# One unbroken stretch of sixteen rows' matmuls per group, in an attention-pooling kernel on eight Trainium2 cores

## The chip, the cores and the metric

One Trainium2 chip, all 8 cores, each with 64 of the 512 batch rows. Nothing is exchanged between cores. The time is that of the slowest core in microseconds (us), measured on the device.

## The reference

For each of 512 rows there are 200 tokens x of 128 features, one candidate vector c of 128 features and a mask of 200 bits. In float32:

```
h       = [x, c, x*c] @ W1 + b1          # 200 x 384 by 384 x 128
h       = h if h >= 0 else a*h
score   = h @ W2 + b2                    # one number per token
weights = softmax(score where mask, else -inf)   # over the 200 tokens
y       = sum over tokens of weights * x         # 128 numbers per row
```

## The kernel before

**The algebra.** Split W1 in three blocks of 128 rows: W1a for x, W1b for c, W1c for x*c. For a row, x @ W1a + (x*c) @ W1c is x @ (W1a + diag(c) W1c), so each row gets a matrix of its own, `w_eff`, and one 128x128 by 128x200 matmul; the rest, c @ W1b + b1, is a bias per row. The leaky part is split as well: a*h is linear, and its share of the score is a dot product of x with a vector per row (`x_weights`) and a constant per row. What is left is a dot product of relu(h) with (1-a) W2 (`relu_weights`).

**The groups.** A core's 64 rows are 16 quads of 4 rows. Quads are handled in five groups of 4, 4, 4, 3 and 1 quads (`GROUP_QUADS`). The first three groups (48 rows) finish by "spreading", the last two (16 rows) by "turning".

**The engines.** Each engine has its own instruction list, written out by hand, and runs it in order; semaphores tie them together. Only the order of the lists sets the order of the work.

- TensorE. `hidden(quad)` (line 488 does the matmuls): 4 rows' matmuls of x by `w_eff`, in pairs of rows, into three PSUM banks used in turn; a pair waits for the relu of the pair that used its bank. `x_dots(k, quads)` (line 530) and `relu_dots(k, quads)` (line 540): the score dot products of group k, 4 rows at a time on four quarters of the array, with 12 columns of weights each, all accumulated in one bank `s_bank`. `x_dots` waits until VectorE has read the scores of the group before; `relu_dots` waits for the relus and releases `scores_ready`. `spread_half(half)` (line 562): for 8 rows (half of a group), 8 bf16 matmuls that copy each row's 200 softmax numerators and their total to all 128 partitions, in `w_banks`. It waits for `parts_ready` of its group, for the totals of the half before to be read, and, quadrant by quadrant, for `weights_used`, the weighted sums of the half before. `turn(k)` (line 575) and `turned_sums(k)` (line 593) do the same job for the last two groups by matmul: the numerators are transposed, VectorE copies them to SBUF (`turned`), and matmuls by token-major x sum over the tokens.
- ScalarE. `relus(quad)` (line 295) reads the hidden bank and writes `relu`. `exps_of(k)` (lines 308, 312) waits for the maximum of group k. It stands behind the relus of group k in the list, but `exps_of(3)` stands ahead of `relus(15)`.
- VectorE. Builds 6 of the 16 quads of `w_eff` early on. Then per group: `mask_and_max(k)` (line 369) adds the mask to the scores and takes the maximum, waiting for `scores_ready`; `cut(k)` (lines 377, 380) splits the numerators in three bf16 parts for the spread and releases `parts_ready`; per half, `invert_totals(half)` (line 387), a reciprocal of the totals, waits for the spread and `weighted_sums(half, quadrants)` (line 399) does 8 multiply-and-sum instructions of a spread row by x, and releases `weights_used` after each quadrant's two. At the end `copy_turned(k)` (line 407), `invert` (line 412), the product y (line 464) and `scale_rows` (line 418).
- GpSimd. Builds the other 10 quads of `w_eff` (lines 245, 249) and the mask rows (lines 235, 240). It waits for `parts_ready` of group 0 ahead of quad 9, of group 1 ahead of the mask rows of block 2 and of group 2 ahead of quad 15, the last.
- SP issues the DMAs of x in 12 chunks (1, 1, 2, 2, 2, 4, 4, 4, 4, 8, 16 and 16 rows), the mask, the token-major x of the last 16 rows, and at the end the store of y and of the two turned groups.

`HALVES` lists the halves of the three spread groups: half 2k and half 2k+1 belong to group k. The prediction calls them S0 to S5.

**The order on TensorE before.** Group 0's four quads with its dots; then for k = 1 and 2: two quads of group k, the first half of group k-1, two more quads, the second half, then the dots of group k; then the tail of the diff below. On VectorE, for each k: maximum and cut of group k, then its two halves; the maximum of group 3 comes between the halves of group 2.

Of the kernel before, what the change touches and what calls it, by code (L numbers as in the profile page):

```python
# [10 lines left out]
QUAD = P // QUADRANT  # L11
# [10 lines left out]
SPREAD_GROUPS = 3  # L22
# [54 lines left out]
def build(nc, x_in, x_tok_in, first_in, second_in, w2_row_in, mask_in, out, out_turned):  # L77
# [3 lines left out]
    with ExitStack() as ctx:  # L81
# [51 lines left out]
        def of(name):  # L133
            for tile, at in ((first, FIRST_AT), (second, SECOND_AT)):
                if name in at:
                    return tile[:, at[name]]

        def upper_halves(words):

            return words.bitcast(bf16).rearrange("p (t h) -> p t h", h=2)[:, :, 1]  # L140

        def row_of(k, r, g):
            return (GROUP_START[k] + r) * QUAD + g
# [4 lines left out]
        def block_of(k):  # L148
            return GROUP_START[k] // PLACES
# [200 lines left out]
        def _(dve):  # L350
            def build_w(quad):
                for row in range(quad * QUAD, (quad + 1) * QUAD):
                    nc.vector.scalar_tensor_tensor(w_eff[:, row, :], of("w1c"), of("cand")[:, row:row + 1], w1a_ps,  # L353
                                                   ALU.mult, ALU.add).then_inc(built, 1)
# [9 lines left out]
            def mask_and_max(k):  # L364
                dve.wait_ge(mask_ready, block_of(k) + 1)
                dve.wait_ge(scores_ready, k + 1)
                if k >= 2:
                    dve.wait_ge(exp_ready, k - 1)
                nc.vector.tensor_tensor_reduce(neg_score[:, k % 2, :], s_bank[:, 0:TOKENS],  # L369
                                               mask_add[:, block_of(k), :],  # L370
                                               scale=-1.0, scalar=-LEAST_MAX, op0=ALU.add, op1=ALU.min,
                                               accum_out=neg_max[:, k % 2:k % 2 + 1]).then_inc(max_ready, 1)

            def cut(k):
                whole, kept = exps[:, k % 2, :], parts[:, k % 2, :]
                dve.wait_ge(exp_ready, k + 1)
                nc.vector.scalar_tensor_tensor(less[:, :], upper_halves(whole), of("less_high"), whole, ALU.mult,  # L377
                                               ALU.add).then_inc(less_ready, 1)
                dve.wait_ge(less_ready, k + 1)
                nc.vector.scalar_tensor_tensor(kept, upper_halves(less[:, :]), of("less_middle"), less[:, :], ALU.mult,  # L380
                                               ALU.add).then_inc(parts_ready, 1)
# [8 lines left out]
            def spread_places():  # L390
                return w_banks[:, :, 0:HALF * W_HALF].rearrange("p g (r t) -> p r g t", t=W_HALF)

            def weighted_sums(half, quadrants=range(QUAD)):
                k, start = HALVES[half]
                places = spread_places()
                for g in quadrants:
                    for r in range(HALF):
                        row = row_of(k, start + r, g)
                        done = nc.vector.tensor_tensor_reduce(  # L399
                            product[:, r * QUAD + g, :], places[:, r, g, 0:TOKENS], x[:, row, :], scale=1.0, scalar=0.0,  # L400
                            op0=ALU.mult, op1=ALU.add, accum_out=weighted[:, row:row + 1])
                    done.then_inc(weights_used, 1)

            def copy_turned(k):
                n, at = GROUP_QUADS[k] * QUAD, row_of(k, 0, 0) - SPREAD_ROWS
                dve.wait_ge(turned_summed, k + 1 - SPREAD_GROUPS)
                nc.vector.tensor_copy(turned[:, :, at:at + n], turned_ps(k)[:, :, 0:n]).then_inc(turned_copied, 1)  # L407
# [40 lines left out]
            dve.wait_ge(const_summed, 1)  # L448
            nc.vector.tensor_scalar(row_const[:, :], const_ps, of("b2"), None, ALU.add).then_inc(const_ready, 1)  # L449
            build_w(12)  # L450
            for k in range(SPREAD_GROUPS):
                mask_and_max(k)
                cut(k)
                invert_totals(2 * k)
                weighted_sums(2 * k)
                if k == SPREAD_GROUPS - 1:
                    mask_and_max(k + 1)
                invert_totals(2 * k + 1)
                weighted_sums(2 * k + 1)
            copy_turned(3)  # L460
            mask_and_max(4)
            dve.wait_ge(weights_used, len(HALVES) * QUAD)
# [10 lines left out]
        def _(pe):  # L473
            def hidden(quad):
                for pair in range(quad * QUAD_PAIRS, (quad + 1) * QUAD_PAIRS):
                    if quad in POOL_QUADS:
                        pe.wait_ge(pool_built, POOL_QUADS.index(quad) + 1)
                    if pair >= EARLY_PAIRS + H_BANKS:
                        pe.wait_ge(relu_ready, pair - H_BANKS + 1)
                    elif pair >= EARLY_PAIRS:  # L480
                        pe.wait_ge(relu_ready, pair - EARLY_PAIRS + 1)
                    for i in range(PAIR):
                        row = pair * PAIR + i
                        if row in X_STARTS:
                            pe.wait_ge(x_loaded[X_STARTS.index(row)], 16)
                        if quad in DVE_QUADS:
                            pe.wait_ge(built, DVE_QUADS.index(quad) * QUAD + row % QUAD + 1)
                        done = nc.tensor.matmul(hidden_of(row), w_eff[:, row, :], x[:, row, :], start=True, stop=True)  # L488
                    done.then_inc(h_ready, 1)
                    if pair == 0:  # L490
                        row_of_w2()
                    if pair == BIAS_BEHIND_PAIR:
                        bias_of_rows()
# [39 lines left out]
            def relu_dots(k, quads):  # L533
                if k == 0:
                    pe.wait_ge(w2_placed, 1)
                last = GROUP_QUADS[k] - 1
                for r in quads:
                    pe.wait_ge(relu_ready, (GROUP_START[k] + r + 1) * QUAD_PAIRS)
                    for g in range(QUAD):
                        done = nc.tensor.matmul(scores(k, g), relu_dot_weights(place_of(k, r)),  # L540
                                                relu[:, row_of(k, r, g), :],
                                                start=False, stop=(r == last))
                if last in quads:
                    done.then_inc(scores_ready, 1)

            def spread_half(half):
                k, start = HALVES[half]
                pe.wait_ge(parts_ready, k + 1)
                if half == 0:
                    pe.wait_ge(relu_ready, EARLY_PAIRS)  # L550
                    pe.wait_ge(const_ready, 1)
                else:
                    pe.wait_ge(totals_read, half)
                weights = upper_halves(parts[:, k % 2, :])
                for r in range(HALF):
                    for g in range(QUAD):
                        if r == 0 and half >= 1:
                            pe.wait_ge(weights_used, (half - 1) * QUAD + g + 1)
                        if r == 0 and half == 0 and g == QUAD - 1:
                            pe.wait_ge(built, len(DVE_QUADS) * QUAD)  # L560
                        at = slice(QUADRANT * g, QUADRANT * g + USED)
                        done = nc.tensor.matmul(w_banks[:, g, r * W_HALF:(r + 1) * W_HALF],  # L562
                                                upper_halves(of("place"))[at, start + r:start + r + 1].to_broadcast(
                                                    [USED, P]), weights[at], start=True, stop=True)
                        done.then_inc(spread, 1)
# [44 lines left out]
            x_dots(0, range(2, 4))  # L610
            relu_dots(0, range(4))
            for k in range(1, SPREAD_GROUPS):
                hidden(4 * k)
                hidden(4 * k + 1)
                spread_half(2 * k - 2)
                hidden(4 * k + 2)
                hidden(4 * k + 3)
                spread_half(2 * k - 1)
                x_dots(k, range(4))
                relu_dots(k, range(4))  # L620
            hidden(12)
            hidden(13)
            spread_half(4)
            hidden(14)
            x_dots(3, range(3))
            relu_dots(3, range(3))
            spread_half(5)
            hidden(15)
            x_dots(4, range(1))
            turn(3)  # L630
            relu_dots(4, range(1))
# [62 lines left out]
```

## Time and profile before

| | us |
|---|---|
| median of 3 runs (52.33 to 52.38) | 52.36 |
| the profiled execution, as timed | 52.56 |
| its span on core 0, the slowest | 50.4 |
| spans of the eight cores | 49.9 to 50.4 |
| TensorE busy (matmuls) | 45.0 |
| VectorE busy | 31.0 |
| ScalarE busy | 26.6 |
| GpSimd busy | 27.5 |

The span runs from the first to the last instruction on one core; the timed value also has what lies around it. In a timeline, merged rows of TensorE overlap a little, since a matmul's start is recorded while the one before is still draining; differences from start to start are therefore used below. Each float32 matmul of 200 columns is recorded as two instructions, so four rows of `hidden` are x8, and 16 dots are x32.

### The profile page before, as it was taken

What the parts mean: (1) busy time and instruction counts of PE and PEld (TensorE: products, weight loads), DVE (VectorE), ACT (ScalarE), POOL (GpSimd) and SP (SyncE); (2) the same over time, 40 slices, a digit from 0 to 9 for tenths busy, and PEclk for the clock granted to TensorE, in tenths of its full rate; (3) what the DMA queues carried; (4) which work ended last, traced back from release to release, by engine and by line L of the source; (5) the groups of instructions that cost most, each with busy time, mean ns of one, the idle gap of its engine ahead of it and who ended that gap; (6) DMA issues with size and microseconds to landing.
All of it is one profiled execution on the core that took longest, in us unless ns stands there. A gap on an engine that the chain in (4) does not pass through costs nothing.

```text
span 50.4 us, 1496 instructions; the slowest of 8 cores (49.9 to 50.4 us)
## 1 busy us (share of the span) xinstructions
PE 45.0 (89%) x550; PEld 33.1 (66%) x550; DVE 31.0 (61%) x166; ACT 26.6 (53%) x78; POOL 27.5 (54%) x36
## 2 busy tenths in 40 slices
PE   2999619999999999999999999999999999999600
PEld 1335316859875996976679699566988657578300
DVE  3007909999994362967946099497436927975230
ACT  0381000399990499695019969800896903827200
POOL 5209809999439829999991899993069200000000
PEclk9999999999999999999999999999999999999999
DMA  0499799999999999999976888761000000000000
GB/s 0 81 283 132 167 313 293 288 312 319 282 388 355 310 338 345 294 382 315 302 189 183 235 204 224 214 159 54 0 0 0 0 0 0 13 0 8 12 5 2
DMA packets 2770, 8.83 MB, mean 175 GB/s; under 512 B 419, under 2 KB 1452, under 8 KB 2508
## 3 DMA queue, kind: packets, MB, share of 16 engines
q1 hardware_dynamic: 2474, 8.50, 57.3%
q10 hardware_dynamic: 290, 0.24, 2.1%
q8 instruction: 4, 0.07, 0.5%
q14 instruction: 2, 0.02, 0.2%
HBM read 8.71 MB, written 0.03 MB: 173 GB/s over the span
## 4 chain that ended last, share of the span: by engine, by line
PE 78%; DMA 12%; SPq 2%; DVE 1%; issue 1%
PE h_bank L488 41%; DMA x<-x_in 12%; PE s_bank L530 12%; PE s_bank L540 11%; PE w_banks L562 3%; PE w_banks L488 3%; SPq L218 2%; PE h_bank L593 2%; PE h_bank L575 2%; PE s_bank L593 1%; PE w_banks L593 1%; DVE y_turned L418 1%; PE w_banks L511 1%; DVE inv_turned L412 0%; DVE turned L407 0%
## 5 line engine op out<-in xcount | busy, mean ns | idle before, releaser
L488 PE MATMUL h_bank<-x,w_eff 128*128 128x200 f32 x120 | 23.1, 341 | 1.6 <-DMA x<-x_in 1.5
L488 PEld LDWEIGHTS h_bank<-x,w_eff 128*128 128x128 f32 x120 | 19.9, 190 | 4.2 <-issue 2.1
L295 ACT ACTIVATE relu<-h_bank,bias 128x200 f32<-128x200 f32 x60 | 20.4, 435 | 1.5 <-PE h_bank L488 1.4
L399 DVE CUSTOM_DVE_ANT_0 product<-w_banks,x 128x200 f32<-128x200 f32 x48 | 13.9, 355 | 0.0
L245 POOL TENSOR_TENSOR w_eff<-first 128x512 f32<-128x512 f32 x10 | 10.4, 1041 | 5.8 <-DVE parts L380 3.7
L249 POOL TENSOR_TENSOR w_eff<-w_eff,first 128x512 f32<-128x512 f32 x10 | 12.7, 1273 | 0.8
L353 DVE SCALAR_TENSOR_TENSOR w_eff<-first,w_banks 128x128 f32<-128x128 f32 x24 | 6.6, 337 | 2.7 <-ACT w_banks L326 2.7
L530 PE MATMUL s_bank<-x,x_weights 128*12 128x200 f32 x128 | 6.6, 334 | 0.0
L540 PE MATMUL s_bank<-relu,relu_weights 128*12 128x200 f32 x128 | 6.4, 333 | 0.0
L308 ACT ACTIVATE exps<-neg_score,neg_max 128x200 f32<-128x200 f32 x3 | 1.4, 463 | 7.7 <-DVE neg_max L369 7.7
L540 PEld LDWEIGHTS s_bank<-relu,relu_weights 128*12 128x12 f32 x128 | 3.6, 93 | 1.6
L387 DVE RECIPROCAL inv_total<-w_banks 128x8 f32<-128x8 f32 x6 | 1.2, 208 | 5.4 <-PE w_banks L562 5.4
L530 PEld LDWEIGHTS s_bank<-x,x_weights 128*12 128x12 f32 x128 | 3.1, 92 | 2.2 <-issue 1.1
L601 PE MATMUL h_bank<-zeros 128*128 128x512 bf16 x10 | 3.6, 537 | 0.9 <-DVE zeros L421 0.9
L399 DVE DVE_READ_ACCUMULATOR2_ANT weighted<- 128x1 f32 x48 | 4.0, 83 | 0.0
L369 DVE CUSTOM_DVE_ANT_0 neg_score<-s_bank,mask_add 128x200 f32<-128x200 f32 x5 | 1.8, 366 | 3.3 <-issue 2.0
L329 ACT ACTIVATE bias<-s_bank,second 128x64 f32<-128x64 f32 x1 | 0.3, 313 | 5.7 <-PE s_bank L503 5.7
L601 PEld LDWEIGHTS h_bank<-zeros 128*128 128x128 bf16 x10 | 1.2, 132 | 2.8 <-issue 1.7
L240 POOL TENSOR_SCALAR mask_add<-mask_low,row_const 128x200 f32<-128x200 f32 x4 | 1.7, 432 | 1.8 <-DVE row_const L449 1.5
L312 ACT ACTIVATE exps<-neg_score,neg_max 128x200 f32<-128x200 f32 x2 | 0.9, 462 | 3.1 <-DVE neg_max L369 3.1
L377 DVE SCALAR_TENSOR_TENSOR less<-exps,second 128x201 f32<-128x201 bf16 x3 | 1.3, 429 | 1.9 <-ACT exps L308 1.9
L326 ACT ACT_TABLE_LOAD x1 | 1.3, 1283 | 2.1 <-issue 2.1
(49 smaller groups left out, 28.5 us busy)
## 6 DMA issues: line engine op xcount, KB each, us to landing
x<-x_in SPq DMA_DIRECT2D x2, 1600.0 KB, 17.4
x_tok<-x_tok_in SPq DMA_DIRECT2D x2, 884.0 KB
x<-x_in SPq DMA_DIRECT2D x4, 400.0 KB, 8.2
x<-x_in SPq DMA_DIRECT2D x1, 800.0 KB, 10.5
x<-x_in SPq DMA_DIRECT2D x3, 200.0 KB, 6.2
x<-x_in SPq DMA_DIRECT2D x2, 100.0 KB, 2.7
first<-first_in ACTq DMA_DIRECT2D x1, 160.0 KB, 2.9
mask<-mask_in SPq DMA_DIRECT2D x1, 100.0 KB, 8.0
```

The lines of the kernel that those rows point to most:

```text
L240: nc.gpsimd.tensor_scalar(mask_add[:, j, :], mask_low[:, j, :], 1.0, row_const[:, j:j + 1], ALU.mult, ALU.add).then_inc(mask_ready, 1)
L245: nc.gpsimd.tensor_tensor(w_eff[:, rows, :], of("w1c").unsqueeze(1).to_broadcast([P, QUAD, H]), of("cand")[:, rows].unsqueeze(2).to_broadc ...
L249: nc.gpsimd.tensor_tensor(w_eff[:, rows, :], w_eff[:, rows, :], of("w1a").unsqueeze(1).to_broadcast([P, QUAD, H]), ALU.add).then_inc(pool_ ...
L295: done = nc.scalar.activation(relu[:, row, :], hidden_of(row), ACT.Relu, bias=bias[:, row:row + 1])
L353: nc.vector.scalar_tensor_tensor(w_eff[:, row, :], of("w1c"), of("cand")[:, row:row + 1], w1a_ps, ALU.mult, ALU.add).then_inc(built, 1)
L369: nc.vector.tensor_tensor_reduce(neg_score[:, k % 2, :], s_bank[:, 0:TOKENS], mask_add[:, block_of(k), :], scale=-1.0, scalar=-LEAST_MAX, ...
L399: done = nc.vector.tensor_tensor_reduce(product[:, r * QUAD + g, :], places[:, r, g, 0:TOKENS], x[:, row, :], scale=1.0, scalar=0.0, op0=A ...
L488: done = nc.tensor.matmul(hidden_of(row), w_eff[:, row, :], x[:, row, :], start=True, stop=True)
L530: nc.tensor.matmul(scores(k, g), dot_weights(row), x[:, row, :], start=(r == 0), stop=False)
L540: done = nc.tensor.matmul(scores(k, g), relu_dot_weights(place_of(k, r)), relu[:, row_of(k, r, g), :], start=False, stop=(r == last))
L593: done = nc.tensor.matmul(summed_ps(k, r)[QUADRANT * g:QUADRANT * (g + 1), :], turned[:, c, at:at + 1].to_broadcast([PART_TOKENS, QUADRANT ...
L601: nc.tensor.matmul(h_bank[0][:, :], zeros[:, 0:1].to_broadcast([P, P]), zeros[:, 0:1].to_broadcast([P, 512]), start=True, stop=True)
```

## The change

TensorE: in stages k = 1 and 2 the four quads of group k are issued without a break; the first half of group k-1 is spread behind them, and the second half behind the dots of group k. In the tail, quads 12 to 14 come without a break, then the half S4, the dots of group 3, quad 15, and then the half S5. VectorE: the maximum of the next group moves between the two halves of a group, and the cut of the next group goes into the middle of the second half's weighted sums. The work itself, its counts and its tiles are the same.

```diff
             build_w(12)
+            mask_and_max(0)
+            cut(0)
             for k in range(SPREAD_GROUPS):
-                mask_and_max(k)
-                cut(k)
                 invert_totals(2 * k)
                 weighted_sums(2 * k)
-                if k == SPREAD_GROUPS - 1:
-                    mask_and_max(k + 1)
+                mask_and_max(k + 1)
                 invert_totals(2 * k + 1)
-                weighted_sums(2 * k + 1)
+                weighted_sums(2 * k + 1, range(0, 2))
+                if k < SPREAD_GROUPS - 1:
+                    cut(k + 1)
+                weighted_sums(2 * k + 1, range(2, QUAD))
             copy_turned(3)
             mask_and_max(4)
...
             for k in range(1, SPREAD_GROUPS):
-                hidden(4 * k)
-                hidden(4 * k + 1)
+                for quad in range(4 * k, 4 * k + 4):
+                    hidden(quad)
                 spread_half(2 * k - 2)
-                hidden(4 * k + 2)
-                hidden(4 * k + 3)
-                spread_half(2 * k - 1)
                 x_dots(k, range(4))
                 relu_dots(k, range(4))
+                spread_half(2 * k - 1)
             hidden(12)
             hidden(13)
+            hidden(14)
             spread_half(4)
-            hidden(14)
             x_dots(3, range(3))
             relu_dots(3, range(3))
+            hidden(15)
             spread_half(5)
-            hidden(15)
             x_dots(4, range(1))
             turn(3)
             relu_dots(4, range(1))
```

## Rows read from the trace of the kernel before

**Rows 1.** The page: its first line, engines' busy shares, the last chain by engine.

```profile
span 50.4 us, 1496 instructions; the slowest of 8 cores (49.9 to 50.4 us)
...
PE 45.0 (89%) x550; PEld 33.1 (66%) x550; DVE 31.0 (61%) x166; ACT 26.6 (53%) x78; POOL 27.5 (54%) x36
...
PE 78%; DMA 12%; SPq 2%; DVE 1%; issue 1%
```

**Rows 2.** Timeline of TensorE, stage k = 1: start, duration, instructions.

```profile
16.38 2.97 PE L488 MATMUL h_bank<-x,w_eff 128*128 128x200 f32 x16
19.29 0.36 PE L562 MATMUL w_banks<-parts,second 12*128 12x201 bf16 x8
...
22.77 1.55 PE L530 MATMUL s_bank<-x,x_weights 128*12 128x200 f32 x32
24.14 1.54 PE L540 MATMUL s_bank<-relu,relu_weights 128*12 128x200 f32 x32
25.61 2.98 PE L488 MATMUL h_bank<-x,w_eff 128*128 128x200 f32 x16
```

**Rows 3.** Timeline of TensorE, the tail.

```profile
39.58 1.21 PE L530 MATMUL s_bank<-x,x_weights 128*12 128x200 f32 x24
40.60 1.20 PE L540 MATMUL s_bank<-relu,relu_weights 128*12 128x200 f32 x24
41.73 0.36 PE L562 MATMUL w_banks<-parts,second 12*128 12x201 bf16 x8
42.02 1.62 PE L488 MATMUL h_bank<-x,w_eff 128*128 128x200 f32 x8
43.57 0.53 PE L530 MATMUL s_bank<-x,x_weights 128*12 128x200 f32 x8
...
44.87 1.09 PE L593 MATMUL h_bank<-x_tok,turned 100*32 100x129 f32 x32
...
47.10 0.65 PE L593 MATMUL s_bank<-x_tok,turned 100*32 100x129 f32 x16 [0.26 <-DVE turned L407]
```

**Rows 4.** Timeline of VectorE.

```profile
19.82 0.21 DVE L387 RECIPROCAL inv_total<-w_banks 128x8 f32<-128x8 f32 x1 [1.31 <-PE w_banks L562]
...
22.19 0.08 DVE L399 DVE_READ_ACCUMULATOR2_ANT weighted<- 128x1 f32 x1
...
36.06 0.43 DVE L377 SCALAR_TENSOR_TENSOR less<-exps,second 128x201 f32<-128x201 bf16 x1 [0.62 <-ACT exps L308]
36.53 0.43 DVE L380 SCALAR_TENSOR_TENSOR parts<-less,second 128x201 f32<-128x201 bf16 x1
...
41.96 0.37 DVE L369 CUSTOM_DVE_ANT_0 neg_score<-s_bank,mask_add 128x200 f32<-128x200 f32 x1 [1.24 <-issue]
...
42.27 0.21 DVE L387 RECIPROCAL inv_total<-w_banks 128x8 f32<-128x8 f32 x1
...
44.64 0.18 DVE L407 COPY turned<-h_bank 100x24 f32<-100x24 f32 x1
```

**Rows 5.** Timeline of ScalarE.

```profile
26.73 2.64 ACT L295 ACTIVATE relu<-h_bank,bias 128x200 f32<-128x200 f32 x8
...
42.37 0.46 ACT L312 ACTIVATE exps<-neg_score,neg_max 128x200 f32<-128x200 f32 x1 [1.94 <-DVE neg_max L369]
```

**Rows 6.** Timeline of GpSimd, its last instruction.

```profile
38.15 1.27 POOL L249 TENSOR_TENSOR w_eff<-w_eff,first 128x512 f32<-128x512 f32 x1
```

**Rows 7.** Line 218, the DMAs of x: duration of an issue, issues, time to landing.

```profile
L218 SPq DMA_DIRECT2D x<-x_in x12: 384/432/1078, 0.7 to 7.7; - x12
...
DMA to landing us min/median/max: 2.7/7.9/19.8
```

**Rows 8.** Timeline of TensorE, behind its first long gap.

```profile
7.39 1.96 PE L488 MATMUL h_bank<-x,w_eff 128*128 128x200 f32 x8 [1.53 <-DMA x<-x_in]
```

**Rows 9.** Core 2 by stretch: us, busy PE, PEld, DVE, ACT, POOL, clock, DMA, GB/s.

```profile
47.00:48.00 1.00, 0.52 (x16) 0.25 (x12) 0.38 (x2) 0.00 (x0) 0.00 (x0) 1.00 0.00 0
...
48.50:49.00 0.50, 0.00 (x0) 0.00 (x0) 0.00 (x0) 0.00 (x0) 0.00 (x0) 0.73 0.00 0
```

## The prediction

> **What bounds the kernel now.** I read the page first, then the chain of waits, then TensorE's instructions in order of time, then VectorE's. The span is 50.4 us, TensorE is busy for 89% of it, and the chain that ended last runs through TensorE for 78% [rows 1]. From 16.38 us on, TensorE has no gap until 47.10-0.26 = 46.84: only the last row notes idle time [rows 2, 3]. So the order of work on TensorE sets the end, except in the tail, where VectorE runs level with it: the copy of the turned weights (line 407) starts at 44.64 us and takes 0.18, so it ends at 44.82, and the sums that need it (line 593) start at 44.87 [rows 3, 4]. That is the place to watch: one engine gaining there gains nothing if the other is late.
>
> I use these names: H is hidden(), four rows a call; S a spread_half(); X and R the x_dots() and relu_dots() of a group. The measurement can tell about 0.2% from no change, which is 0.1 us.
>
> **Prices, start to start on TensorE.** Two calls of H between other kinds (eight rows of x) take 19.29-16.38 = 2.91 us [rows 2]; one call takes 43.57-42.02 = 1.55 [rows 3]. The difference, 1.36, is four rows of H; what is left, 1.55-1.36 = 0.19, is paid once per unbroken run of H. S takes 42.02-41.73 = 0.29 [rows 3]. X with 16 dots takes 24.14-22.77 = 1.37 and R with 16 takes 25.61-24.14 = 1.47 [rows 2]; with 12 dots they take 1.02 and 1.13 [rows 3]. So four dots cost 0.34, and 0.11 is paid once when R is left. As a test of these prices, the old order from 16.38 to the last S: 44 rows of H at 0.34 = 14.96, six runs at 0.19 = 1.14, five S = 1.45, twice 2.84 and once 2.15 for X and R = 7.83; sum 25.38, and the trace has 41.73-16.38 = 25.35.
>
> **What the change does on TensorE.** Group stages k = 1 and 2 go from H H S H H S X R to H H H H S X R S. The first S waits for two more calls of H, the second moves behind R; two runs of H become one, so each stage is 0.19 shorter: 5.63+0.29+2.84+0.29 = 9.05 against 9.23 (16.38 to 25.61) [rows 2]. The tail goes from H H S H X R S H X to H H H S X R H S X. Laid out from 16.38: stage 1 ends at 25.43 (S1 starts at 25.14), stage 2 at 34.48 (S3 at 34.19), three calls of H (4.08+0.19) end at 38.75, S4 starts there, X at 39.04, R at 40.06, H15 at 41.19, and S5 starts at 42.74. Before, S5 started at 41.73 [rows 3]. Put as a difference: four more rows of H stand ahead of S5 (+1.36), and there are two runs fewer (-0.38), so S5 starts **0.98 us later**. All three runs that vanish are worth 0.57 to TensorE, so the last R would be left at 44.87-0.57 = 44.3.
>
> **Changes of kind, by the trace and by a rule.** The trace prices the entry into H at 0.19 and the exit from R at 0.11, and the new order drops only entries into H [rows 2, 3]. The Trainium skill, TensorEngine Tiling (Key Properties), says that changing the tiling mode drains TensorE. By that rule every change of kind counts, from R to S as well: 15 changes before S5 become 13. At 0.11 to 0.19 each, S5 would start 0.98 to 1.14 us later instead of 0.98. The sum stays with the rows.
>
> **What follows on VectorE.** From the start of an S to the reciprocal behind it takes 19.82-19.29 = 0.53 [rows 2, 4], at the last S 42.27-41.73 = 0.54 [rows 3, 4]. The reciprocal and eight weighted sums take 44.64-42.27 = 2.37 until the copy starts, the copy 0.18 [rows 4]. VectorE is in order, and the copy stands behind the sums of S5. In the new order: reciprocal at 42.74+0.54 = 43.28, copy 45.65 to 45.83, first turned sum at 45.88. TensorE meanwhile does X, turn and R of the last group; from 43.57 to 44.87 that is 1.30 [rows 3], so from 42.74+0.29 = 43.03 to 44.33, and then it has nothing for **1.5 us**. The turned sums start 45.88-44.87 = 1.01 later on these absolute numbers, 0.98 as a difference. I take 0.98, as the sum of the old order came out 0.03 long.
>
> Behind that nothing catches up: turned sums, turn, copy, the last sums (at 47.10 in the old trace, released by the copy [rows 3]), reciprocal, scaling and the DMA of the last result follow one another as before. The masked maximum of the last group (0.37 and an accumulator read) now runs right behind the copy, at 45.8, and its exp (0.46) [rows 5] ends at 46.8; the turn that needs it is due at about 47.3.
>
> **Waits that I cost at nothing, and their margins.**
> - S1 and S3 now stand behind the weighted sums of the half before. These end at 22.19+0.08 = 22.27, that is 2.98 behind the start of their S (19.29) [rows 2, 4]. The new S comes 0.29+2.84 = 3.13 behind. Margin 0.15 us for the last of four waits. If a weighted sum slowed by a tenth (0.24 us over eight), each would cost 0.1. The price is 0 to 0.2 for both; I take 0.
> - cut(1) and cut(2) now stand behind two quadrants of sums (four sums, 1.15 us), but the maximum ahead of them is also earlier. The maximum starts 0.23 behind the end of R (41.96 against 41.73) [rows 3, 4]; with its 0.45, the reciprocal's 0.13, 1.15 of sums and a cut of 0.47+0.43 [rows 4] this gives parts 2 at 27.9 and parts 3 at 37.0, where the old trace has the latter at 36.96. S2 wants them at 31.06, S4 at 38.75. The remaining two quadrants end at 38.1, 0.6 ahead of S4.
> - GpSimd waits for parts 3 and then builds the matrices of quad 15, which end at 38.15+1.27 = 39.42 in the old trace [rows 6]. H15 wants them at 41.19. Hidden; without that cover each tenth late would be a tenth.
> - ScalarE must keep up with 16 rows in one stretch. It does eight relus in 2.64 [rows 5], 0.33 a row, against TensorE's 0.34, and starts 26.73-25.61 = 1.12 behind the start of H [rows 2, 5]. Three banks give TensorE 2.2 us ahead of the first pair's release, which comes at 1.8. Zero. The maximum of group 3 is at 41.7 (old 41.96), so exp and the relus of quad 15 end at about 44.0, when the last R wants them at 43.95: up to 0.1, inside the 1.5 us that TensorE is idle.
> - x: H6 wants its rows 0.28 earlier, at 19.3. The issues are out by 7.7+0.4 and the slowest takes 19.8, landing by 27.9 [rows 7]; the last chunk is first wanted at 34.5. These rows don't time H6's own chunk; if it came just in time for the old order, its price would be those 0.28. As the median chunk takes 7.9 [rows 7] I take no wait.
> - SP and the DMA queues: the order of issues is unchanged; y's store is issued about 0.9 later and is in front of the others as before. On all of it 0 to 0.1.
>
> **The sum.** The profiled execution took 52.56 us, 2.16 more than its span. Plus 0.98 makes 53.54. The median of the runs is 0.20 below the profiled one, so the median becomes 52.36+0.98 = **53.3 us**. Range of this case: 53.1 (an entry into H worth 0.3 instead of 0.19) to 53.6 (0.2 of waits at S1 and S3).
>
> **Rivals.**
> 1. *TensorE stays the bound (the other side).* If the turned sums could start when the last R is left, the 0.57 of three drains would be gain: 51.8. It needs the copy at 44.3, with S5 starting at 42.74: 1.6 us for 0.54+2.37+0.18 = 3.1 us of work. The point at which it decides is S5 before 41.2. For it speaks that TensorE is 89% busy; against it the copy's 0.05 us of slack in the old trace. Only a much dearer entry into H, about 0.7 each, would bring it. 0.04.
> 2. *Both effects cancel.* Entries into H worth 0.6 instead of 0.19 would make 52.4. Nothing in the rows supports that. 0.03.
> 3. *The waits at S1 and S3 bind.* The margin is 0.15, and if the sums are slower beside X and R, or the release slower, both S stall by 0.2 to 0.3, and everything behind: 53.8. 0.10.
> 4. *The clock falls in the new gap.* On core 2, TensorE is busy for 0.52 us of the stretch from 47 to 48 and not behind it, and the mean granted clock in 48.50 to 49.00 is 0.73: in it the clock began to fall from full towards its half level of 1.2 GHz [rows 9]. But core 0's gap of 1.53 us ahead of 7.39 [rows 8] left the clock full in every slice of the page. The new gap is 1.5. From 45.88 on TensorE has about 2.6 us of work on the chain (47.75-44.87 less its one wait of 0.26) [rows 3]; at half clock throughout that is +2.6, and for a fall midway +1.3. That gives 53.3+1.3 = 54.6. The Trainium skill, TensorE: Matmul & The Clock Gate (Part 1), says that throttled is the default state and activity releases it, which points the same way. 0.10.
> 5. *The run price doesn't vanish* (the 0.19 comes with every eight rows, so the change doesn't save what it should): S5 is 1.36 later, 53.7. Against it, four rows and eight pay the same. 0.05.
>
> The forecast has the remaining 0.68. The range must leave out at most 2 in 10: 52.9 to 53.9 leaves out the rivals 1, 2 and 4 (0.17). Slower by over 0.2% hold the forecast and rivals 3 to 5, 0.93; faster 0.04, same 0.03.
>
> **What would show each step.** S5 (line 562) starts near 42.7; TensorE idles about 1.5 us ahead of line 593, released by VectorE's copy at line 407, near 45.8; the timeline of TensorE shows unbroken blocks x32 of line 488 (16 rows take 5.63, not 5.82); the chain of waits gets a piece of line 399 that it did not have. The prediction is wrong if TensorE's tail has no gap, if line 562 shows a wait for line 399, or if the granted clock after 45 us is under 1.

## The result, and the profile after

The changed kernel takes **55.00 us** (median of 4 runs, 54.95 to 55.02) against 52.37 of the kernel before, measured beside it: slower by a factor of 1.049 (95% interval 1.046 to 1.053). The forecast was 53.3, with 53.9 as the upper end. The direction was right, the time was 1.7 us off, and the case that came true is rival 4, which had 0.10. In some executions, of the old order and of the new, two to eight cores run at a granted clock of 0.81 for some 5 to 15 us in the middle of the kernel and the time is longer; the totals of e1 to e4 come from such executions, and are given but not compared.

The order of work did what was worked out. This is the timeline of TensorE on core 5, the slowest (start, duration, instructions, and in brackets the idle time ahead and what ended it):

```profile
16.02 5.68 PE L490 MATMUL h_bank<-x,w_eff 128*128 128x200 f32 x32
21.64 0.36 PE L564 MATMUL w_banks<-parts,second 12*128 12x201 bf16 x8
21.93 1.55 PE L532 MATMUL s_bank<-x,x_weights 128*12 128x200 f32 x32
23.29 1.54 PE L542 MATMUL s_bank<-relu,relu_weights 128*12 128x200 f32 x32
24.76 0.36 PE L564 MATMUL w_banks<-parts,second 12*128 12x201 bf16 x8
25.05 5.68 PE L490 MATMUL h_bank<-x,w_eff 128*128 128x200 f32 x32
...
42.34 0.36 PE L564 MATMUL w_banks<-parts,second 12*128 12x201 bf16 x8
42.62 0.53 PE L532 MATMUL s_bank<-x,x_weights 128*12 128x200 f32 x8
...
45.47 1.78 PE L595 MATMUL h_bank<-x_tok,turned 100*32 100x129 f32 x32 [1.40 <-DVE turned L407]
47.00 1.11 PE L595 MATMUL w_banks<-x_tok,turned 100*32 100x129 f32 x16
...
49.13 1.09 PE L595 MATMUL s_bank<-x_tok,turned 100*32 100x129 f32 x16 [0.26 <-DVE turned L407]
```

One stage, 16.02 to 25.05, takes 9.03 (forecast 9.05; 9.23 in [rows 2]). From 16.02 to the start of S5 it is 26.32, against 25.35 before: 0.97 more, where 0.98 was forecast. S5 to the first turned sum is 3.13, the same as 44.87-41.73 = 3.14 in [rows 3], and in it there is now a gap of 1.40 us, ended by VectorE's copy. Up to here the prediction holds to a few hundredths, but for the gap (1.5 forecast).

Then comes what the prediction held to be unlikely. From the first turned sum to the last group of them is 3.66 us here, 2.23 in [rows 3]; the block x32 takes 1.78 instead of 1.09. The stretches of the same core say why (us, busy PE, PEld, DVE, ACT, POOL, granted clock, DMA share, GB/s):

```profile
44.00:45.00 1.00, 0.07 (x4) 0.00 (x0) 1.00 (x9) 0.00 (x0) 0.00 (x0) 1.00 0.00 0
45.00:46.00 1.00, 0.53 (x16) 0.53 (x20) 0.82 (x8) 0.27 (x1) 0.00 (x0) 0.85 0.00 0
46.00:47.00 1.00, 1.00 (x24) 1.00 (x20) 0.17 (x1) 0.55 (x2) 0.00 (x0) 0.50 0.13 25
```

TensorE is idle through most of 44 to 45, and within the next microsecond its clock falls to the half level, 1.2 GHz, and stays there to the end of the span. The cores side by side show that this is what makes the slowest one slow (span, mean granted clock):

```profile
core 0: 50.7 us, clock 1.000
core 1: 50.9 us, clock 0.994
core 2: 50.9 us, clock 1.000
core 3: 51.7 us, clock 0.948
core 4: 51.4 us, clock 0.966
core 5: 52.9 us, clock 0.932
core 6: 51.5 us, clock 0.958
core 7: 50.8 us, clock 1.000
```

All eight have the gap of 1.39 to 1.41 us. The four that kept their clock through the last sums (0, 1, 2, 7) need 5.53 to 5.56 us from the first turned sum to the end of the span, as in the kernel before (5.53 to 5.59). The other four need 5.89, 6.13, 6.49 and 7.43, the more the earlier their clock fell: on core 5 about 0.2 us behind the first turned sum, on core 4 about 2.4 us behind it. Over the four timed executions, 23 of the 32 cores show a mean clock under 0.97, as those four do, and each execution has at least one near 0.93. The time is that of the slowest core, so nearly every execution pays nearly the full price.

### The profile page after: what moved, and what is told of

The parts are those of the page before. It is cut to its first block, busy times and chain, and to the rows that moved or that the text cites. A ratio compares the mean times of both kernels' runs of the same rounds, so it can differ in the third digit from the quotient of the medians.

```text
span 52.9 us, 1496 instructions; the slowest of 8 cores (50.7 to 52.9 us)
## 1 busy us (share of the span) xinstructions
PE 46.9 (89%) x550; PEld 34.8 (66%) x550; DVE 30.4 (57%) x166; ACT 26.9 (51%) x78; POOL 27.5 (52%) x36
## 4 chain that ended last, share of the span: by engine, by line
PE 74%; DMA 11%; DVE 6%; SPq 2%; issue 1%
PE h_bank L490 38%; DMA x<-x_in 11%; PE s_bank L532 11%; PE s_bank L542 10%; DVE product L399 4%; PE w_banks L564 4%; PE h_bank L595 3%; PE w_banks L490 3%; SPq L218 2%; PE s_bank L595 2%; PE w_banks L595 2%; PE h_bank L577 1%; DVE y_turned L418 1%; PE w_banks L513 1%; DVE turned L407 1%
## 5 line engine op out<-in xcount | busy, mean ns | idle before, releaser
L490 PE MATMUL h_bank<-x,w_eff 128*128 128x200 f32 x120 | 22.3, 338 | 0.7 <-DMA x<-x_in 0.5
L603 PE MATMUL h_bank<-zeros 128*128 128x512 bf16 x10 | 4.2, 603 | 0.9 <-DVE zeros L421 0.9
L595 PE MATMUL h_bank<-x_tok,turned 100*32 100x129 f32 x32 | 1.8, 394 | 1.4 <-DVE turned L407 1.4
L595 PEld LDWEIGHTS h_bank<-x_tok,turned 100*32 100x32 f32 x32 | 1.3, 150 | 1.8 <-DVE turned L407 1.8
```

Source lines behind the costliest of these rows:

```text
L595: done = nc.tensor.matmul(summed_ps(k, r)[QUADRANT * g:QUADRANT * (g + 1), :], turned[:, c, at:at + 1].to_broadcast([PART_TOKENS, QUADRANT ...
L603: nc.tensor.matmul(h_bank[0][:, :], zeros[:, 0:1].to_broadcast([P, P]), zeros[:, 0:1].to_broadcast([P, 512]), start=True, stop=True)
```

## The experiments

Two theories stood at the start: the order costs 1.0 us and the fallen clock the rest; or the slow last sums belong to the new order in some other way. The experiments e1 to e4 are read by their tails alone; e7, e9 and e11 are the kernels of e1, e2 and e3 once more. The kernel before was measured again beside each batch: 52.53 us beside e5 to e8, 52.34 beside e9 to e12.

**e1 and e7: fill the gap.** The edit, ahead of `turned_sums(3)` on TensorE:

```diff
             relu_dots(4, range(1))
+            for i in range(6):
+                nc.tensor.matmul(h_bank[1][:, :], zeros[:, 0:1].to_broadcast([P, P]),
+                                 zeros[:, 0:1].to_broadcast([P, 512]), start=True, stop=True)
             turned_sums(3)
```

> The changed kernel with six bf16 matmuls of zeros (128x512) put on TensorE between the last relu_dots and the first turned sum, so that the 1.4 us in which it waits for VectorE's copy are mostly filled (a warm-up matmul of this size starts 0.21 us behind the one before at full clock, so about 1.3 us). They write a bank that is free. Theory (the order costs 1.0 us, the fallen clock the rest): the clock stays full to the last sum and the time is 53.3 (53.1 to 53.5). Rival (the slow last sums come from something else, a port or the order of the instructions): still 54.9 to 55.1. Rival (the fill delays the sums): 53.6 to 54.

> The kernel of e1 once more. There all eight cores kept the full clock to the last sum and took 5.5 to 5.6 us from the first turned sum to the end, as in the kernel before, where four cores of the changed kernel took 5.9 to 7.4; but a lower clock in the middle of the kernel hid the total. Theory: 53.3 (53.1 to 53.5). Rival: 55.

Measured: e1 55.7 in all, but on all eight cores no idle time ahead of the turned sums and 5.51 to 5.60 us from the first of them to the end. e7: **53.32 us** (53.31 to 53.56), 1.016 times the kernel before (1.012 to 1.020). TensorE on core 2 of e7:

```profile
43.70 0.53 PE L542 MATMUL s_bank<-relu,relu_weights 128*12 128x200 f32 x8
44.39 1.25 PE L633 MATMUL h_bank<-zeros 128*128 128x512 bf16 x5 [0.16 <-issue]
45.63 1.09 PE L595 MATMUL h_bank<-x_tok,turned 100*32 100x129 f32 x32
46.53 0.62 PE L595 MATMUL w_banks<-x_tok,turned 100*32 100x129 f32 x16
47.09 0.52 PE L577 MATMUL h_bank<-second,exps 128*100 128x4 f32 x4
47.86 0.65 PE L595 MATMUL s_bank<-x_tok,turned 100*32 100x129 f32 x16 [0.26 <-DVE turned L407]
```

The turned sums come no earlier than in the changed kernel (3.13 behind S5), the block x32 is back at 1.09, and the time is the forecast's 53.3. One of the six fills has no record in this trace. Useless work in the gap gives back 55.0-53.3 = 1.7 us: that is the clock. What remains is the order: 53.32-52.53 = 0.8 us here, 1.0 in e9 below.

**e2, e9, e10: a smaller gap.** The same with three fills, or one.

> As e1 with three such matmuls, so that some 0.8 us of idle time are left. If the clock falls for any idle time of this order, near 55.0; if it is the length of the gap that decides, 53.3 as in e1; something between means that it falls on some cores or in some executions only.

> The kernel of e2 once more (three fills, a gap of 0.64 us instead of 1.40). There the clock stayed full to the last sum on all eight cores, and the total was hidden by a lower clock in the middle. Theory: a gap of this length costs nothing in clock: 53.3 (53.2 to 53.5), as with six fills. Rival: any gap has its share of falls, 54 or more.

> The changed kernel with one fill: a gap of about 1.1 us. If the fall depends on the idle time, somewhere between 53.3 and 55.0; 53.3 says that the deciding length lies between 1.1 and 1.4 us in this tail, 55 that it lies between 0.64 and 1.1.

Measured: e2 55.8 in all, e9 **53.34** (53.26 to 53.61), 1.021 times the kernel before (1.017 to 1.025); with 0.64 to 0.65 us of idle time, none of the 16 cores profiled had a lower clock in the turned sums. e10 53.45, but its four runs are 53.25, 53.35, 53.55 and 55.29, and in its profile one core of eight fell late, in the last sums. (On two of the eight the fill has no record, and the trace notes 1.40 idle.) This is core 2 of e10, idle for 1.08:

```profile
45.33 1.09 PE L595 MATMUL h_bank<-x_tok,turned 100*32 100x129 f32 x32 [1.08 <-DVE turned L407]
46.24 0.62 PE L595 MATMUL w_banks<-x_tok,turned 100*32 100x129 f32 x16
46.79 0.52 PE L577 MATMUL h_bank<-second,exps 128*100 128x4 f32 x4
47.56 0.98 PE L595 MATMUL s_bank<-x_tok,turned 100*32 100x129 f32 x16 [0.26 <-DVE turned L407]
```

```profile
47.00:48.00 1.00, 0.74 (x16) 0.65 (x19) 0.26 (x2) 0.42 (x2) 0.00 (x0) 0.86 0.00 0
48.00:49.00 1.00, 0.55 (x12) 0.09 (x4) 0.37 (x2) 0.00 (x0) 0.00 (x0) 0.50 0.02 6
```

So it is not that any gap lets the clock fall, and there is no sharp length either. Counted over all timed executions, these cores had a mean clock under 0.97, that is, a fall before or in the last sums: none of 32 with the gap filled (e7), none of 32 at 0.65 us (e9), 6 of 32 at 1.08 (e10), 13 of 24 at 1.29 (e11 below, without its fourth execution), and at 1.40 us 23 of 32 in the changed kernel and 30 of 48 in e8. The 55.29 of e10 is an execution in which one core's mean clock was 0.929.

**e3 and e11: the gap without the new order.** In the kernel before, ahead of `copy_turned(3)` on VectorE:

```diff
+            for i in range(5):
+                nc.vector.tensor_tensor_reduce(idle[:, i, :], x[:, 0, :], x[:, 1, :], scale=1.0, scalar=0.0,
+                                               op0=ALU.mult, op1=ALU.add, accum_out=idle_sum[:, i:i + 1])
             copy_turned(3)
```

> The kernel before, in its own order, with five more multiply-and-sum instructions on VectorE ahead of the copy of the turned weights (0.286 us each, 1.43 us; their result is not used). TensorE then idles about 1.4 us at the same place, with nothing of the new order. Theory: 52.36+1.4 for the delay plus the price of the fallen clock as in the changed kernel (55.0-53.3 = 1.7): 55.5 (55.2 to 55.8). Rival (the new order itself slows the last sums): 53.8.

> The kernel of e3 once more (the old order with 1.43 us more of VectorE work ahead of the copy). In e3 two of eight cores fell to half clock and took 6.5 us from the first turned sum to the end, the others 5.5 to 5.6. Theory: 52.36+1.43+1.7 = 55.5 (54.9 to 55.8), some cores at half clock. Rival (only the new order lets it fall): 53.8.

Measured: e3 55.86 in all; e11 **54.85** (three runs 54.76 to 54.88, one at 60.31) against 52.34. TensorE idles 1.29 us. In e3 two cores of eight fell (6.5 us from the first turned sum to the end), in e11 four: 5.98, 5.98, 6.02 and 7.01; the others have 5.51 to 5.61. Core 0 of e11:

```profile
46.09 1.34 PE L597 MATMUL h_bank<-x_tok,turned 100*32 100x129 f32 x32 [1.29 <-DVE turned L408]
47.19 1.11 PE L597 MATMUL w_banks<-x_tok,turned 100*32 100x129 f32 x16
48.22 0.83 PE L579 MATMUL h_bank<-second,exps 128*100 128x4 f32 x4
49.31 1.09 PE L597 MATMUL s_bank<-x_tok,turned 100*32 100x129 f32 x16 [0.26 <-DVE turned L408]
```

The old order loses its clock just as the new one does once it has such a gap. The rival that blames the order falls. The price was smaller than I expected: 54.85-52.34-1.43 = 1.1 instead of 1.7. The gap is shorter here, 1.29, and the slowest core's clock fell later, about 0.7 us behind its first turned sum instead of 0.2; whether the shorter gap is the reason is open.

**e8: the tail edit alone.** The kernel before with `hidden(14)` ahead of `spread_half(4)` and `hidden(15)` ahead of `spread_half(5)`, nothing else.

> The kernel before with the tail edit alone on TensorE (quad 14 ahead of S4, quad 15 ahead of S5); stages 1 and 2 and VectorE's list as before. By the prices of the prediction S5 comes 1.36-0.19 = 1.17 later, and the gap ahead of the turned sums is the same 1.4 us, since it is VectorE's work behind S5 against TensorE's. Theory: 53.5 with a full clock, 55.2 (54.9 to 55.4) with the clock's fall on the slowest core. Rival (the stretch of sixteen rows in stages 1 and 2 is what costs): 52.4.

Measured: **55.59** (55.37 to 56.47), 1.057 times the kernel before (1.050 to 1.063). Five of its eight cores fell. TensorE on the slowest, core 6:

```profile
15.88 2.97 PE L488 MATMUL h_bank<-x,w_eff 128*128 128x200 f32 x16
...
42.59 0.36 PE L562 MATMUL w_banks<-parts,second 12*128 12x201 bf16 x8
...
45.72 1.95 PE L593 MATMUL h_bank<-x_tok,turned 100*32 100x129 f32 x32 [1.40 <-DVE turned L407]
```

S5 comes 26.71 behind the start of stage 1, 1.36 more than before, not the 1.17 that I expected. My expectation was mis-summed: up to S5 this order has six runs of H, as many as the old one, so nothing is saved ahead of it. With 1.36 the sum is 52.36+1.36+1.7 = 55.4. So the tail edit alone brings both losses: quad 15 ahead of S5 puts 1.36 us of matmuls ahead of VectorE's last chain, and the gap that this leaves takes the clock. The stages' edit is worth 26.32-26.71 = -0.39 us up to S5 on top of it, two runs of H fewer. This trace also has the full price of the half clock: on core 6 the mean clock is 0.53 already in 45.50 to 46.00, and from its first turned sum to the end it takes 7.58 us, 2.0 more than the 5.56 and 5.57 of its cores 0 and 2.

**e12: quad 15 back behind S5, the rest as changed.**

> The changed kernel with the last two lines of the tail edit undone: S5 ahead of quad 15, as before; the rest as changed (two stages of sixteen rows, three quads ahead of S4). TensorE would reach S5 at 41.2, but S4 starts at 38.75 and its weighted sums end 2.98 later, at 41.73, where S5 stood before. Theory: the 0.57 us saved are lost in that wait, S5 does not come later than before, there is no gap ahead of the turned sums, and the time is 52.3 to 52.5. Rival (the drains pay even so): 51.8.

Measured: **52.31** (52.08 to 52.60), ratio 1.000 (0.997 to 1.002). Core 4:

```profile
38.42 0.36 PE L564 MATMUL w_banks<-parts,second 12*128 12x201 bf16 x8
...
40.88 0.27 PE L564 MATMUL w_banks<-parts,second 12*128 12x201 bf16 x3
41.46 0.35 PE L564 MATMUL w_banks<-parts,second 12*128 12x201 bf16 x5 [0.31 <-DVE weighted L399]
41.74 1.62 PE L490 MATMUL h_bank<-x,w_eff 128*128 128x200 f32 x8
```

S5 is split: its last quadrants wait for VectorE's sums of S4. From 40.88 to 41.74 it holds TensorE for 0.86 us instead of 0.29, so the 0.57 of the three saved runs goes into that wait. From the start of stage 1 to the first turned sum all eight cores take 28.44 to 28.46, against 28.47 to 28.50 in the kernel before. In this order the stretch of sixteen rows neither helps nor hurts.

**e4, e5, e6: take VectorE's copy off the chain.** In the changed kernel the copy stands behind eight sums, but needs none of them. e5:

```diff
-                weighted_sums(2 * k + 1, range(0, 2))
+                weighted_sums(2 * k + 1, range(0, 2 if k < SPREAD_GROUPS - 1 else 1))
                 if k < SPREAD_GROUPS - 1:
                     cut(k + 1)
-                weighted_sums(2 * k + 1, range(2, QUAD))
+                if k < SPREAD_GROUPS - 1:
+                    weighted_sums(2 * k + 1, range(2, QUAD))
             copy_turned(3)
+            weighted_sums(5, range(1, 2))
             mask_and_max(4)
-            dve.wait_ge(weights_used, len(HALVES) * QUAD)
-            dve.wait_ge(totals_read, len(HALVES))
-            nc.vector.tensor_tensor(y[:, :], weighted[:, :], inv_total[:, :], ALU.mult).then_inc(y_ready, 1)
+            weighted_sums(5, range(2, 3))
             for r in range(GROUP_QUADS[3]):
                 invert(3, r)
             copy_turned(4)
+            weighted_sums(5, range(3, QUAD))
+            dve.wait_ge(weights_used, len(HALVES) * QUAD)
+            dve.wait_ge(totals_read, len(HALVES))
+            nc.vector.tensor_tensor(y[:, :], weighted[:, :], inv_total[:, :], ALU.mult).then_inc(y_ready, 1)
```

On SP, the store of y goes behind that of group 3. e4 differs in that both y and the reciprocals stand behind the second copy and all the sums, and y's store is first. e6 is the kernel before with the tail of e5 on VectorE and SP.

> The changed kernel with VectorE's copy of the turned weights, which stands behind all eight sums of the last half, moved behind the first two (one quadrant); the other six, the masked maximum of the last group, the second copy and the reciprocals follow in the order in which TensorE needs them. The copy is then due at 44.0 to 44.2 on the prediction's time axis and TensorE leaves the last relu_dots at 44.3: no gap, and the 0.57 us of the three runs that vanished come out as gain. Theory: 51.8 (51.7 to 52.1), clock full. Rival (the new order is no gain even with TensorE as the bound): 52.4 or more. Rival (the clock falls in any case): over 53.

> As e4, but with the reciprocals of group 3's sums and the second copy ahead of the last quadrant's sums on VectorE, and the store of y issued behind that of group 3. In e4 the turned sums started 1.54 us behind the start of S5 (3.14 in the changed kernel) with no gap, but from there to the end it took 5.83 to 5.90 us instead of 5.55, as y's store and group 3's now stood in front of the last store on SP. Theory: both fixed, 5.55 again; by the sum 52.36 - 0.57 = 51.8 (51.6 to 52.0), the clock full to the last sum. Rival (three runs fewer are worth nothing when TensorE is the bound): 52.3 or more.

> The kernel before, in its own order on TensorE, with the same tail on VectorE and SP as e5. TensorE leaves the last relu_dots at 44.87 on the axis of the old trace and the copy was ready at 44.82, so an earlier copy gives nothing. Theory: 52.3 to 52.4, and e5 is 0.5 to 0.6 below it, the price of the three runs. Rival (the copy was the bound before, and e5's gain has nothing to do with the order): equal to e5.

Measured: e4 54.5 in all; the turned sums start 1.54 to 1.56 us behind S5 instead of 3.14, without a gap, the clock stays full in them, and from there to the end it takes 5.82 to 5.90. e5: **51.75 us** (five executions 51.38 to 51.95, one 53.50; ratio 0.984, 0.980 to 0.989), the fastest of all, with 5.58 to 5.62 at the end. e6: 52.61 as the median of twelve; seven of them are 52.17 to 52.61, with a median of 52.41, and five are 53.04 to 55.73; why is open. Of the seven, the ratio is 0.998 (0.995 to 1.002). First e5, then e6, the same places on TensorE:

```profile
16.13 5.68 PE L495 MATMUL h_bank<-x,w_eff 128*128 128x200 f32 x32
...
42.45 0.36 PE L569 MATMUL w_banks<-parts,second 12*128 12x201 bf16 x8
...
44.00 1.08 PE L600 MATMUL h_bank<-x_tok,turned 100*32 100x129 f32 x32
```

```profile
16.83 2.97 PE L492 MATMUL h_bank<-x,w_eff 128*128 128x200 f32 x16
...
42.19 0.36 PE L566 MATMUL w_banks<-parts,second 12*128 12x201 bf16 x8
...
45.29 1.08 PE L597 MATMUL h_bank<-x_tok,turned 100*32 100x129 f32 x32
```

From the start of stage 1 to the first turned sum, e5 takes 27.87, e6 28.46, the kernel before 44.87-16.38 = 28.49; on all eight cores e5 and e6 are within 0.01 of these. The difference of 0.59 agrees with the three vanished runs of H at 0.19 each (0.57 in rival 1). The early copy alone gives nothing (0.1, inside its interval); the new order alone loses 2.6; together they gain 0.7 to 0.8.

## Why the prediction was wrong, point by point

- **Prices and the new order: right.** Stage 9.03 (9.05), 16 rows 5.62 (5.63), S5 0.97 later (0.98). The prediction's estimate by the rule that every change of kind counts was 0.98 to 1.14 later; the measured 0.97 is at its lower end, where it meets the sum from the rows. The Trainium skill, TensorEngine Tiling (Key Properties), says that a change of tiling mode drains TensorE. The rows agree in so far as an entry into H cost 0.19 and an exit from R 0.11; that these are drains is not shown.
- **VectorE sets the tail: right.** The gap is 1.40, ended by line 407 (1.5 forecast). S5 to the turned sums is unchanged. With the copy moved forward, in e5, it is 44.00-42.45 = 1.55.
- **The waits costed at nothing: right.** S1 did not stall (25.05-24.76 = 0.29, the price of an S), and from stage 1 to S5 the whole takes 26.32 where the prices without any wait give 42.74-16.38 = 26.36. So none of the new waits for VectorE, ScalarE, GpSimd or x cost anything up to S5. Rivals 3 and 5 did not occur: both have S5 later than 0.98, and e7 has the same order with a full clock and takes 53.32.
- **The clock at nothing in the sum, rival 4: the step that failed.** The sum took the last sums behind the gap at full clock. Rival 4 named the mechanism and the place, and undervalued its chance and its price.

  (1) An early gap stood for a late one. [rows 8] is a gap of 1.53 us ahead of 7.39 that kept its clock, and I let it outweigh core 2, whose clock began to fall 1.2 us after its last matmul [rows 9]. Other cores would not have corrected this: the kept traces have 18 such gaps near the start, of 1.0 to 1.7 us, and behind every one the matmuls of `hidden` start 0.17 us apart, as at full clock elsewhere (1.36 us for the x8 of four rows). But the old trace has seven more cores of the kind of [rows 9]. This is core 3, whose last matmul ends at 47.28:

```profile
48.50:49.00 0.50, 0.00 (x0) 0.00 (x0) 0.00 (x0) 0.00 (x0) 0.00 (x0) 0.56 0.00 0
```

  Its clock began to fall 1.3 us behind that matmul; on the other six it was 2.5 to 4.1 us. So two of eight fell within the 1.5 us of the forecast gap, at the very end of the kernel. This reading was in the old trace and was not made.

  (2) The time is that of the slowest of eight. If each core fell with the chance of 2 in 8 that these cores give, and independently, at least one would in 9 of 10 executions; this is an estimate. Measured were 23 of 32 cores, more than two in eight. A fall can also come when work has begun again, as on cores 3, 4 and 6 of the changed kernel, 1.2 to 2.4 us behind the first turned sum.

  (3) The price was taken for a fall midway, 1.3. The slowest core is the one whose clock fell first: core 5 lost 7.43-5.55 = 1.9 us, and the median execution 1.7. The upper bound of 2.6 was too high, as half clock throughout cost 2.0 in e8. The Trainium skill, TensorE: Matmul & The Clock Gate (Part 1), says that the throttled clock is the default and activity releases it; core 5, at 0.50 behind its idle time, and e7, at full clock with the gap filled, agree.
- **The range.** It left rival 4 out as 0.10. With the time going by the slowest core, that case, 54.6 by the prediction and 55.0 as measured, should have been inside it.

## What to carry to other kernels

Where a new order leaves TensorE idle for more than a microsecond ahead of work that ends the kernel, work out the case in which the rest runs at half clock and give it a real chance, and on many cores take the slowest core rather than the average one. Merging runs of full-array matmuls paid its 0.19 us per run here only once the other engine's last chain was shortened: move the instruction for which TensorE waits ahead of those for which nobody waits. If the gap can't be closed, a few matmuls of zeros in it are cheap insurance (55.0 to 53.3 here).

## What was not expected of the hardware

The clock fell in a kernel whose TensorE is 89% busy, after a gap of 1.3 to 1.4 us that followed more than 30 us without one; at 0.65 us it held on 16 cores of 16 in the profiles, at 1.08 us on 7 of 8. Gaps of 1.0 to 1.7 us near the start [rows 8] did not do it in any of 18 cases; why is open, as is why at the same late gap some cores fall and others don't. Three fills of 128x512, which still leave 0.65 us idle, are worth as much as six (53.34 and 53.32).
